# Edge-maximum passes of a graph network: gathered rows transposed into the sum first, tensor work one group further apart

**Profiler page.** One profiled execution on the slowest core, in us unless ns is written; L12 is line 12 of the kernel. 1 busy time (PEld: TensorE's weight loads), 2 busy tenths in 40 slices (PEclk: granted clock), 3 DMA queues, 4 the chain that ended last, 5 costly groups with the idle time before them and its releaser, 6 DMA issues. The chain is left out here.

```text
span 13468.3 us, 190871 instructions
## 1 busy us (share of the span) xinstructions
PE 8099.5 (60%) x43167; PEld 6876.0 (51%) x43168; DVE 7031.8 (52%) x14119; ACT 2201.5 (16%) x6082; POOL 7476.5 (56%) x7807
## 2 busy tenths in 40 slices
PE   3777444443355535666456355555648877886887
PEld 3666344343344434555344255554546666665665
DVE  4555311111433335888688845555655555555555
ACT  0010000000111110000000000003423333332333
POOL 2777577776366614777300057770027766775776
PEclk6555566665565668888688676666679999998999
DMA  2222555555322214666444234443325544553554
GB/s 73 89 89 88 143 98 95 97 97 111 81 67 67 67 13 140 199 202 199 111 128 135 66 105 132 132 131 84 90 67 153 153 125 141 153 154 114 153 153 135
DMA packets 1058180, 1558.40 MB, mean 116 GB/s; under 512 B 340400, under 2 KB 512092, under 8 KB 1058128
## 3 DMA queue, kind: packets, MB, share of 16 engines
q1 hardware_dynamic: 667296, 920.90, 23.2%
q0 software_dynamic: 329776, 470.23, 15.9%
q10 hardware_dynamic: 61056, 166.75, 3.2%
HBM read 1223.25 MB, written 333.93 MB: 116 GB/s over the span
## 5 line engine op out<-in xcount | busy, mean ns | idle before, releaser
L1438 POOL DMA_INDIRECT T<-gather_d,srci x2496 | 2451.4, 982 | 1856.1 <-PEq L70 1096.6
L1069 PE MATMUL PS<-T 128*128 x3392 | 1138.5, 428 | 1038.0 <-DMA T<-gather_d,slot_idx 455.4
L732 POOL DMA_INDIRECT added_d<-T,slot_idx x840 | 1306.1, 1555 | 364.3 <-issue 193.0
L1551 DVE TENSOR_TENSOR_SCAN T<-T,PS 128x512 f32<-128x512 f32 x624 | 798.7, 1280 | 1258.2 <-PE PS L1480 1244.2
L1069 PEld LDWEIGHTS PS<-T 128*128 128x128 f32 x3392 | 771.7, 260 | 1224.6 <-issue 1165.8
L1466 PE MATMUL PS<-T 128*128 128x128 f32 x4992 | 1002.2, 283 | 338.6 <-DMA T<-gather_d,srci 325.6
L1244 PE MATMUL PS<-T 128*128 128x260 f32 (+1 forms) x3360 | 870.4, 421 | 517.8 <-DVE T L1293 314.4
L1031 POOL DMA_INDIRECT T<-wide_d,slot_idx x848 | 953.8, 1125 | 379.2 <-issue 207.0
L1070 PE MATMUL PS<-T,ident 128*128 128x256 f32 (+1 forms) x3392 | 1076.5, 410 | 0.0
L686 PE MATMUL PS<-T 128*128 128x128 f32 x1680 | 433.5, 439 | 1037.4 <-ACT T L715 1037.4
L504 POOL DMA_INDIRECT T<-score_d,slot_idx x848 | 844.5, 996 | 373.6 <-issue 177.9
(11 more groups left out here) (249 smaller groups left out, 16023.4 us busy)
## 6 DMA issues: line engine op xcount, KB each, us to landing
T<-onehot_t_d SPq DMA_DIRECT2D x1258, 256.0 KB
T<-step_first_d SPq DMA_DIRECT2D x624, 256.0 KB, 3.3
edge_rows_d<-T ACTq DMA_DIRECT2D x212, 512.0 KB
T<-step_src_d SPq DMA_DIRECT2D x422, 256.0 KB
T<-edge_rows_d SPq DMA_DIRECT2D x210, 512.0 KB
onehot_t_d<-T SPq DMA_DIRECT2D x212, 256.0 KB
edge_rows_d<-T ACTq DMA_DIRECT2D x212, 256.0 KB
T<-edge_rows_d SPq DMA_DIRECT2D x210, 256.0 KB
```

Of the source, the lines that this page charges most:

```text
L732: gp.indirect_dma_start(added_d[k][:, :], bass.IndirectOffsetOnAxis(ap=slot_idx[:, k:k + 1], axis=0), quad(OUT8, g)[:, u * P:(u + 1) * P], ...
L1069: T_.matmul(spot(g, u), part(quad(OT8, g), u), T2[:, bass.ds(bs[4 * g + u] * width, width)], start=True, stop=False)
L1438: gp.indirect_dma_start(part(R[n % RING], u), None, gather_d[:, :], bass.IndirectOffsetOnAxis(ap=srci[:, k:k + 1], axis=0)).then_inc(rows_ ...
L1551: V.tensor_tensor_scan(SC[i], MK[r], bank(2 + i), SC[1 - i][:, GROUP * P - 1:GROUP * P], ALU.add, ALU.max).then_inc(scanned.h, 1)
```

**Starting point.**

| what | value |
|---|---|
| time, median of 3 runs | 13469.09 us (13466.53 to 13470.57) |
| the profiled execution's own time | 13470.11 us |
| its span in the trace | 13468.3 us |
| mean granted TensorE clock | 0.743 |
| the three passes in the trace | about 10,000 to 13,426 us |
| TensorE busy in a pass, 11,700 to 12,200 us | 429.23 of 500 us, granted clock 1.00 |
| GpSimd busy in the same stretch | 381.50 us, 390 gathers |
| VectorE and ScalarE busy there | 276.76 and 181.93 us |

**Computes.**

```python
def _edge_conv(x, src, dst, W1, b1, W2, b2, n_nodes):
    xi = x[dst]
    xj = x[src]
    m = jnp.concatenate([xi, xj - xi], axis=-1)
    h = jax.nn.relu(m @ W1 + b1) @ W2 + b2
    agg = jax.ops.segment_max(h, dst, num_segments=n_nodes)
    return jnp.where(jnp.isfinite(agg), agg, 0.0)
...
x = jax.nn.relu(_edge_conv(x, src, dst, W1_in, b1_in, W2_in, b2_in, n))
x = jax.nn.relu(_edge_conv(x, src, dst, W1_hid, b1_hid, W2_hid, b2_hid, n))
x = _edge_conv(x, src, dst, W1_out, b1_out, W2_out, b2_out, n)
```

**Modification.** The gathered rows now come first in the PSUM sum, as a transposing matmul (`is_transpose=True`), and the product with the one-hots is added to them. TensorE's order in one turn becomes turn of n-1, edges of n+1, products of n, ends of n-2. ScalarE and VectorE are shifted to match, GpSimd and SyncE fetch one more group at the end of a pass, and the last two groups' ends are done after the loop.

```diff
 @block.gpsimd
-    for n in range(GROUPS):
+    for n in range(GROUPS + 1):
         gp.wait_ge(edges_made.h, edges_made.done(n - RING))
...
 @block.sync
+    hots(GROUPS, trips, 0)
...
 @block.tensor
-    def make_edges(n, j, r):
-        pe.wait_ge(hots_in[r].h, hots_in[r].at(16 * j + 16))
-        pe.wait_ge(rows_in[r].h, rows_in[r].at(64 * j + 64))
-        pe.wait_ge(laid.h, laid.done(n))
-        pe.wait_ge(relued.h, relued.done(n - 2))
-        for u in range(GROUP):
-            T_.matmul(part(bank(r % 2), u), part(AB[r % 2], u), part(OT[r], u), start=True, stop=False)
-            last = T_.matmul(part(bank(r % 2), u), part(R[r], u), ident[:, :], start=False, stop=True)
-        last.then_inc(edges_made.h, 1)
+    def make_edges(n, j, r):
+        edges = bank(r % 2)
+        pe.wait_ge(rows_in[r].h, rows_in[r].at(64 * j + 64))
+        pe.wait_ge(relued.h, relued.done(n - 2))
+        for u in range(GROUP):
+            T_.matmul(part(edges, u), part(R[r], u), ident[:, :], start=u == 0, stop=False, is_transpose=True)
+        pe.wait_ge(hots_in[r].h, hots_in[r].at(16 * j + 16))
+        pe.wait_ge(laid.h, laid.done(n))
+        for u in range(GROUP):
+            last = T_.matmul(part(edges, u), part(AB[r % 2], u), part(OT[r], u), start=False, stop=u == GROUP - 1)
+        last.then_inc(edges_made.h, 1)
...
+    make_edges(0, 0, 0)
     with pe.Fori(0, trips) as j:
         for r in range(RING):
             n = j * RING + r
-            make_edges(n, j, r)
             turn(n - 1, 1 - r % 2)
+            make_edges(n + 1, j + (r + 1) // RING, (r + 1) % RING)
             make_products(n, r % 2)
-            make_ends(n - 1, 1 - r % 2)
+            make_ends(n - 2, r % 2)
     turn(GROUPS - 1, 1)
+    make_ends(GROUPS - 2, 0)
     make_ends(GROUPS - 1, 1)
...
 @block.scalar
-            relu(n, r % 2)
             turn_out(n - 1, 1 - r % 2)
-            lay(n + 1, 1 - r % 2, bs[r % 2 * GROUP:r % 2 * GROUP + GROUP])
+            relu(n + 1, 1 - r % 2)
+            lay(n + 2, r % 2, bs[r % 2 * GROUP:r % 2 * GROUP + GROUP])
...
 @block.vector
+        V.memset(ST[i], 0.0)
...
             scan(n, j, r)
-            add(n - 1, 1 - r % 2, bs[r % 2 * GROUP:r % 2 * GROUP + GROUP])
+            add(n - 2, r % 2, bs[r % 2 * GROUP:r % 2 * GROUP + GROUP])
             mark_ends(n, r % 2, j * per_trip + (r * GROUP + LEAD))
```

More of the change, by code:

```diff
@@ L1442, in _, with hots @@
                 def _(sp):
+                    def hots(n, j, r):
+                        sp.wait_ge(edges_made.h, edges_made.done(n - RING))
+                        sp.dma_start(OT[r], onehot_t_d[:, bass.ds(j * (per_trip * P) + (r * GROUP + LEAD) * P, GROUP * P)]).then_inc(hots_in[r].h, 16)
                     with sp.Fori(0, trips) as j:
@@ L1446, in _ @@
                             s0 = j * per_trip + (r * GROUP + LEAD)
-                            sp.wait_ge(edges_made.h, edges_made.done(n - RING))
-                            sp.dma_start(OT[r], onehot_t_d[:, bass.ds(j * (per_trip * P) + (r * GROUP + LEAD) * P, GROUP * P)]).then_inc(hots_in[r].h, 16)
+                            hots(n, j, r)
                             sp.wait_ge(scanned.h, scanned.done(n - RING))
@@ L1456, in _ @@
                         s.lead(pe)
-                    for s in (turned, ends_made):
-                        s.lead(pe, 1)
-                    def make_edges(n, j, r):
-                        pe.wait_ge(hots_in[r].h, hots_in[r].at(16 * j + 16))
-                        pe.wait_ge(rows_in[r].h, rows_in[r].at(64 * j + 64))
-                        pe.wait_ge(laid.h, laid.done(n))
-                        pe.wait_ge(relued.h, relued.done(n - 2))
-                        for u in range(GROUP):
-                            T_.matmul(part(bank(r % 2), u), part(AB[r % 2], u), part(OT[r], u), start=True, stop=False)
-                            last = T_.matmul(part(bank(r % 2), u), part(R[r], u), ident[:, :], start=False, stop=True)
-                        last.then_inc(edges_made.h, 1)
+                    turned.lead(pe, 1)
+                    ends_made.lead(pe, 2)
                     def turn(n, i):
@@ L1520, in turn_out @@
                         S_.activation(ST[i], bank(4 + i), ACT.Copy).then_inc(turned_out.h, 1)
-                    lay(0, 0, numbers_at(act, brow, LEAD, GROUP, BLOCKS))
+                    first = numbers_at(act, brow, LEAD, 2 * GROUP, BLOCKS)
+                    lay(0, 0, first[0:GROUP])
+                    lay(1, 1, first[GROUP:])
+                    relu(0, 0)
                     with act.Fori(0, trips) as j:
@@ L1526, in _ @@
                             if r % 2 == 0:
-                                bs = numbers_at(act, brow, j * per_trip + (r * GROUP + LEAD + GROUP), 2 * GROUP, BLOCKS)
-                            relu(n, r % 2)
+                                bs = numbers_at(act, brow, j * per_trip + ((r + 2) * GROUP + LEAD), 2 * GROUP, BLOCKS)
                             turn_out(n - 1, 1 - r % 2)
-                            lay(n + 1, 1 - r % 2, bs[r % 2 * GROUP:r % 2 * GROUP + GROUP])
+                            relu(n + 1, 1 - r % 2)
+                            lay(n + 2, r % 2, bs[r % 2 * GROUP:r % 2 * GROUP + GROUP])
                     turn_out(GROUPS - 1, 1)
@@ L1542, in _ @@
                         s.lead(dve)
-                    added.lead(dve, 1)
+                    added.lead(dve, 2)
                     def scan(n, j, r):
@@ L1568, in _ @@
                             if r % 2 == 0:
-                                bs = numbers_at(dve, brow, j * per_trip + (r * GROUP + LEAD - GROUP), 2 * GROUP, BLOCKS)
+                                bs = numbers_at(dve, brow, j * per_trip + (r * GROUP + LEAD - 2 * GROUP), 2 * GROUP, BLOCKS)
                             scan(n, j, r)
-                            add(n - 1, 1 - r % 2, bs[r % 2 * GROUP:r % 2 * GROUP + GROUP])
+                            add(n - 2, r % 2, bs[r % 2 * GROUP:r % 2 * GROUP + GROUP])
                             mark_ends(n, r % 2, j * per_trip + (r * GROUP + LEAD))
                     c.close(trips)
-                    add(GROUPS - 1, 1, numbers_at(dve, brow, LEAD + (GROUPS - 1) * GROUP, GROUP, BLOCKS))
-            for s in (edges_made, products_made, relued, scanned, end_hots, turned, ends_made, turned_out, added):
+                    ends = numbers_at(dve, brow, LEAD + (GROUPS - 2) * GROUP, 2 * GROUP, BLOCKS)
+                    add(GROUPS - 2, 0, ends[0:GROUP])
+                    add(GROUPS - 1, 1, ends[GROUP:])
+            for s in (products_made, scanned, end_hots, turned, ends_made, turned_out, added):
                 s.passed(GROUPS + RING)
-            laid.passed(GROUPS + 1 + RING)
+            for s in (edges_made, relued):
+                s.passed(GROUPS + 1 + RING)
+            laid.passed(GROUPS + 2 + RING)
             for r in range(RING):
-                rows_in[r].passed(64 * trips)
-                hots_in[r].passed(16 * trips)
+                rows_in[r].passed(64 * (trips + (r == 0)))
+                hots_in[r].passed(16 * (trips + (r == 0)))
                 firsts_in[r].passed(16 * trips)
```

**Effect.** New time over old: 1.0025, so close to no change.

| what | before | after |
|---|---|---|
| time, median (14 runs each, same chip) | 13466.58 us | 13497.14 us |
| lowest to highest | 13438.95 to 13492.38 | 13476.62 to 13517.07 |
| ratio, 95% interval | | 1.0025 (1.0016 to 1.0033) |
| span of the profiled execution | 13468.3 us | 13498.8 us |
| TensorE busy, 11,700 to 12,200 us | 429.23 us | 385.01 us |

What follows compares the result with a forecast made beforehand. The prediction took GpSimd's issue of the gathers to bound the passes. To 13469 us it added 15 us for the spare group and 5 us for collisions, giving 13489 us, range 13420 to 13545 us.

Steps and rivals of the forecast that it cites:

- the line of 0.2%: Whole kernel: chances 0.23 for faster by over 0.2%, 0.40 for within 0.2%, 0.37 for slower by over 0.2%.
- GpSimd sets the pace: Edge-maximum passes: GpSimd's issue of 2496 gathers is the limit; fewer, quicker matmuls only give TensorE slack.
- the 0.30 us wait for no other engine: Before each gather: GpSimd idles 0.30 us without waiting for another engine, making 5.1 us a group of four.
- The spare 209th group: End of each pass: last landing moves by four gathers, about 5 us; three passes, plus 15 us.
- The comparison's collisions: Gathers starting under VectorE's comparison: similar share of hits, 0 to 0.03 us more a group, taken as 5 us.
- The price of all collisions before: All gathers of the kernel before: mean 37 ns above an undisturbed gather's, 92 us in all.
- the price of one: A gather starting under the comparison: 1.40 us, until just after the comparison's end; usual 0.95 us.
- the averaging over the phase: Comparison's place against the gathers: landing varies by nearly a gather's period, so a similar share of hits was expected.
- strongest way to a faster kernel: Comparison locks into a phase missing the gathers' starts: most of 92 us comes back, 13392 us.
- a bad phase: Comparison locks where it hits the gathers' starts: 0.15 us more a group, near 13580 us.

**Why the prediction was nearly right, and where it was off.**

What sets the pace in these passes is GpSimd: a gather of about 0.944 us, 0.30 us of idle time that no other engine lengthens, and the next, 832 times a pass. The change made the kernel 31 us slower (13466.58 to 13497.14 us, ratio 1.0025 with 1.0016 to 1.0033). The forecast was 20 us slower (13469 to 13489 us), so the loss was 11 us larger. It was past the line of 0.2% that the forecast had put at a chance of 0.37 (0.40 for less), though the interval takes in both sides of that line. The main cause of the 31 us: VectorE's comparison, which makes the one-hots of the segment ends, now starts more often just ahead of a gather, and that gather then gets going only about when the comparison is over. With the comparison left out, the gathers' busy time in the changed kernel fell by 117.6 us, in the kernel before by 90.8 us: 26.8 us of collisions more. The rest that the change costs was 8 us in the two kernels without the comparison (medians of 13395.38 and 13387.01 us, four runs each).

That the total came near is partly luck, for two misses offset each other in part: by the traces the collisions grew by 22 us more than forecast, and the spare group cost, net of the shorter end of a pass, 6 us less than forecast. What then remains is the scatter ahead of the first gather (5.7 us less in the profiled execution of the changed kernel).

**GpSimd sets the pace, so a lighter TensorE wins nothing of itself.** Right. The issue of a pass, from the start of its first gather to the end of its last, followed GpSimd's own time in every run: 1040.0 us for 832 gathers and 1045.0 us for 836 without the comparison, at 1.25 us each. TensorE's busy time fell from 429 to 385 of 500 us, and became waiting: over the three passes 434.1 us for gathered rows in place of 325.6, and 338.2 us for the scan. The forecast's words that the 0.30 us wait for no other engine are not quite what the trace before shows (28 of them in 900 us end with a signal of TensorE), but none of them is over 0.32 us, so nothing hangs on it.

**The spare 209th group: plus 15 us, as savings and additions behind the last gather of a pass cancel.** Right in kind, too large in the net. The 12 gathers cost 14.8 us of issue in the pair without the comparison. But each tail, from the last gather of a pass to the next pass's first or the kernel's end, became 1.5 to 2.2 us shorter, 5.7 us in all: in the changed kernel the last scan starts 4.9 us after the last gather's end, against 6.6 us before. Both halves of the change add to that. With the new order alone, where relu no longer lies between that landing and the last products, it was 5.7 us; with the transposes alone, which shorten the edges, 6.1 us. With the spare group taken out of the changed kernel, issue and tails together were 6.4 us shorter by the trace. The medians could not show it (ratio 1.0021 against 1.0025).

**The comparison's collisions: plus 5 us, as the landing varies by nearly a gather's period, so the share of hits stays alike.** This is the term that was mis-sized: it is plus 27 us, or 0.043 us a group, outside the 0 to 0.03 us that the forecast allowed it. The price of all collisions before held (92 us forecast, 90.8 us gone when the comparison was left out), and so did the price of one, 1.40 us in place of 0.95. But that gather did not end just after the comparison, as the forecast read it: it ended 0.82 us after it, so it waits for the comparison and then runs almost whole. What failed was the averaging over the phase, that is, over where in GpSimd's period of 1.25 us the comparison starts. Counted in the traces, comparisons that start 0.7 to 1.2 us after the start of a gather, the stretch from which they still run when the next one is due, are 309 of 618 before and 442 of 618 after; those at 1.0 to 1.2 us, the costliest place, are 139 before and 202 after. Why the starts came to lie there is not shown. TensorE waits for landings 541 times in the changed kernel and 338 times before, which would tie the comparison closer to GpSimd's beat; but with the new order alone it waits 143 times and with the transposes alone 576 times, and both have fewer collisions. The forecast's strongest way to a faster kernel, a phase that misses the starts, and its opposite, a bad phase, were thus both real: the change as a whole met the second, and each half alone, below, went some way to the first.

**It is the comparison's place, and not the overlap or TensorE's work: shown by moving it.** With the comparison put ahead of the last of VectorE's four adds, half a microsecond earlier and all work kept, the changed kernel went from ratio 1.0025 to 0.9968. Each half of the change shifts the place too, and each alone is faster than the kernel before: the transposes alone in the old order gave 0.9961 (13433.89 against 13477.74 us), the new order alone, with the old matmuls, 0.9965 (13427.63 us). The comparison there starts at 0.7 to 1.2 us behind a gather's start in 278 and 156 cases, and the mean of a gather was 966 and 957 ns, against 982 before and 993 with both halves. With both halves together more of them run on into the next gather's start. In the table, the busy time of the gathers is set against that of the kernel with as many gathers and no comparison:

| kernel | gathers, mean ns | busy over the kernel without comparison, us | comparisons at 0.7 to 1.2 us | ratio |
|---|---|---|---|---|
| before | 982 | 90.8 | 309 | 1 |
| the change | 993 | 117.6 | 442 | 1.0025 |
| change, without the spare group | 994 | 119.6 | 402 | 1.0021 |
| change, comparison ahead of the fourth add | 963 | 44.0 | 232 | 0.9968 |
| transposes alone | 966 | 50.9 | 278 | 0.9961 |
| new order alone | 957 | 29.4 | 156 | 0.9965 |

The Trainium skill, page "SBUF — State Buffer", section "Who interferes with whom", says that a VectorE instruction with two SBUF inputs contends with a GpSimd instruction that reads SBUF. The comparison has two SBUF inputs, and the trace agrees that a gather behind it waits (1.38 us in place of 0.94). The adds and the scan each have one input in PSUM, and with them alone left the mean gather was 946 ns, so they cost a gather nothing that shows. The Trainium skill, same page, section "SBUF: two separate sides", says that the one that starts first has the shared ports for its whole instruction and the other is fully blocked. With the comparison first, that comes near what the trace shows. With the gather first it does not hold here for the whole gather: a comparison that starts well inside a gather takes its 0.69 us, and the gather its 0.94 us.

What stays open is what part of a gather needs the shared path. The runs show that which of the two waits is settled about 0.045 us ahead of the gather's start in the trace (the section on what was not expected has the numbers). That the halves alone are faster is a matter of where their comparisons happen to fall; another data set or group size might turn it round, which no run tried.

**What to carry to other kernels.**

Where an engine issues back to back with only its own overhead between, as GpSimd here with 0.30 us between gathers, work spared elsewhere does not shorten the stage, but it shifts when the other engines' instructions start, and so what they collide with. Ask of every change off the limiting path where it moves the instructions that can block the limiting one, and compare the limiting instruction's mean duration (here 982 ns before, 993 with the change, 957 with the new order alone) before any wait. A variant that keeps the work and moves the blocking instruction by a part of the period tells in one run whether a small gain or loss is of the change or of the phase.

**What the runs showed that was not expected.**

What a collision costs, and whom, follows from the two starts. Grouped by the comparison's start after the running gather's start, in the trace of before, the mean lengthening of the next gather was 0.002 us up to 0.7 us, then 0.06, 0.17, 0.27, 0.37 and 0.47 us for each further tenth: the next gather ends as if it had begun some 0.12 us before the end of the comparison. Some seventy comparisons started within the first tenth after a gather's start; that gather and the next were longer by 0.002 us on average.

Close to the gather's start it turns round, and it is the comparison that waits. In the trace of before, all comparisons that start 0.05 to 0.06 us ahead of a gather take 0.69 us and the gather 1.45 to 1.46 us; all that start from 0.04 us ahead to 0.01 us behind leave the gather at 0.94 to 0.95 us and themselves take 0.71 to 0.765 us. Further off than 0.05 us ahead or 0.025 us behind, no comparison is over 0.70 us. So a gather does hold the comparison off, but by 0.07 us at most, where the comparison holds a gather off by up to 0.52 us. In the changed kernel, the durations of the comparison (minimum, median, maximum in ns) and then one of the long ones:

```profile
L1573 DVE TENSOR_TENSOR T<-iota,dend x624: 691/693/766, 10005.4 to 13453.8; 128x512 f32<-128x512 f32 x156
```

```profile
13124.97 0.76 DVE L1573 TENSOR_TENSOR T<-iota,dend 128x512 f32<-128x512 f32 x1 [0.26 <-DVE H L831]
13125.00 0.94 POOL L1438 DMA_INDIRECT T<-gather_d,srci  x1 [0.30 <-issue]
```

And a comparison of 0.69 us a group, in stages where VectorE is busy just over half of the time, costs 0.7% to 0.9% of the whole kernel through an engine that it shares no data with: 97 us of 13484 in the kernel before.
